# Moving the buffer of gathered expert rows, and what is ordered before the expert loop, in a graph and mixture-of-experts layer

## The edit

The buffer of gathered rows moves from byte 16384 to byte 0 of the arena, over the small tables. The last transposes of the gates, and the copies behind them, move from behind the expert loop to ahead of it, and TensorE waits for all of these copies before the loop. TensorE reads the place of a tile's weights at the head of a turn, reads its expert there too, and waits on `w_ready` before the second layer. GpSimd no longer waits for experts 0 to 2 ahead of its first loads, and signals them behind the first two issues.

```diff
--- before.py
+++ after.py
@@ -185,7 +185,7 @@
         xg_t = at(S + 4096, [2, KD, P])
         hg_t = at(S + 8192, [2, KF, P])
         y_sb = at(S + 10240, [2, D])
-        yg = at(4 * E_BASE, [2, NT, D])
+        yg = at(0, [2, NT, D])
 
         def small(k, *shape):
             return at(640 * k, list(shape))
@@ -597,9 +597,6 @@
                         out=xs, out_offset=bass.IndirectOffsetOnAxis(ap=slot[0:rows(t), k, t:t + 1], axis=0),
                         in_=x2n[0:rows(t), t, :], in_offset=None).then_inc(scattered, 16)
 
-            for e in range(3):
-                pool.wait_ge(ew_in[e], 16)
-                pool.sem_inc(w_ready, 1)
             pool.wait_ge(xg_in[1], 16)
             pool.wait_ge(mix_ps, NT)
             late = [3, 4, 5, 6, 7, 8, 12, 13, 14]
@@ -610,10 +607,10 @@
 
             load_next()
             load_next()
-            for e in range(3, EXP):
+            for e in range(EXP):
                 pool.wait_ge(ew_in[e], 16)
                 pool.sem_inc(w_ready, 1)
-                if late:
+                if e >= 3 and late:
                     load_next()
 
             pool.wait_ge(route_ready, 1)
@@ -765,6 +762,9 @@
                 act.wait_ge(xgt_ps[a], 1)
                 act.activation(xg_t[:, a, :, :], bank[4 + a][:, :].rearrange("p (k n) -> p k n", k=KD),
                                copy).then_inc(xgt_saved[a], 1)
+            for t in FC_TILES[-1]:
+                act.wait_ge(gt_ps, t + 1)
+                act.activation(gates_t[:, t * P:(t + 1) * P], bank[t % 2][0:EXP, 0:P], copy).then_inc(gt_saved, 1)
             act.wait_ge(eb1_in, 16)
             act.wait_ge(route_ready, 1)
             n = act.value_load(npair[0:1, 0:1], min_val=1, max_val=(MAXT - 3) // 2)
@@ -781,9 +781,6 @@
                     act.wait_ge(xgt_ps[a], j + 2)
                     act.activation(xg_t[:, a, :, :], bank[4 + a][:, :].rearrange("p (k n) -> p k n", k=KD),
                                    copy).then_inc(xgt_saved[a], 1)
-            for t in FC_TILES[-1]:
-                act.wait_ge(gt_ps, t + 1)
-                act.activation(gates_t[:, t * P:(t + 1) * P], bank[t % 2][0:EXP, 0:P], copy).then_inc(gt_saved, 1)
 
         @block.vector
         def _(dve):
@@ -1418,14 +1415,18 @@
 
             for f in range(len(FC_TILES) - 1):
                 turn_gates(f)
-            pe.wait_ge(route_ready, 1)
-            n = pe.value_load(npair[0:1, 0:1], min_val=1, max_val=(MAXT - 3) // 2)
             pe.wait_ge(x2_ready, NT)
             for a in range(2):
                 pe.wait_ge(xg_in[a], 16)
                 turn_rows(a)
+            turn_gates(len(FC_TILES) - 1)
+            pe.wait_ge(gt_saved, NT)
+            pe.wait_ge(route_ready, 1)
+            n = pe.value_load(npair[0:1, 0:1], min_val=1, max_val=(MAXT - 3) // 2)
             with pe.Fori(0, n) as j:
-                lies = []
+                e = [pe.value_load(te[0:1, bass.ds(2 * j + a, 1)], min_val=0, max_val=EXP - 1) for a in range(2)]
+                lies = [pe.value_load(lies_at[0:1, bass.ds(2 * j + a, 1)], min_val=expert_at(EXP - 1),
+                                      max_val=expert_at(0)) for a in range(2)]
                 for a in range(2):
                     pe.wait_ge(w1_ready[a], j + 1)
                     pe.wait_ge(xgt_saved[a], j + 1)
@@ -1436,12 +1437,11 @@
                                             xg_t[:, a, k, :], start=(k == 0), stop=(k == KD - 1),
                                             skip_group_check=True)
                     ins.then_inc(h_ps[a], 1)
-                    lies.append(pe.value_load(lies_at[0:1, bass.ds(2 * j + a, 1)], min_val=expert_at(EXP - 1),
-                                              max_val=expert_at(0)))
                 for a in range(2):
                     pe.wait_ge(xg_in[a], 16 * (j + 2))
                     turn_rows(a)
                 for a in range(2):
+                    pe.wait_ge(w_ready, e[a] + 1)
                     pe.wait_ge(hg_ready[a], j + 1)
                     pe.wait_ge(y_saved[a], j + 1)
                     for k in range(KF):
@@ -1450,11 +1450,9 @@
                                         start=(k == 0), stop=(k == KF - 1))
                     ins.then_inc(y_ps[a], 1)
 
-            turn_gates(len(FC_TILES) - 1)
             pe.wait_ge(b2_in, 16)
             for t in range(NT):
                 r = rows(t)
-                pe.wait_ge(gt_saved, NT if t >= 2 else t + 1)
                 if t >= 2:
                     pe.wait_ge(gb_added, t - 1)
                 pe.matmul(bank[2 + t % 2][0:r, :], gates_t[:, t * P:t * P + r], b2_sb[:, :],
```

## The program it belongs to

```python
logits = xt @ router_w.T + router_b
probs = softmax(logits)
topk_p, topk_i = lax.top_k(probs, 2)
gates = sum(onehot(topk_i, 16) * topk_p[..., None], axis=1)
for w1e, b1e, w2e, b2e, ge in experts:      # 16 experts, 512 -> 256 -> 512
    h = gelu(xt @ w1e.T + b1e)
    y = h @ w2e.T + b2e
    out += y * ge[:, None]
```

## Baseline

| | before |
|---|---|
| median of 3 runs | 777.12 us (773.8 to 778.85) |
| the profiled execution, its time and its span | 778.85 us, 777.1 us |
| TensorE matmul busy | 703.3 us (91%) |
| VectorE busy | 459.0 us (59%) |
| ScalarE busy | 232.6 us (30%) |
| GpSimd busy | 127.1 us (16%) |

### One profiled run, no edit

One profiled execution on the slowest core, in us unless ns is written; L12 is line 12 of the kernel. 1 busy time (PEld: TensorE's weight loads), 2 busy tenths in 40 slices (PEclk: granted clock), 3 DMA queues, 4 the chain that ended last, 5 costly groups with the idle time before them and its releaser, 6 DMA issues.

```text
span 777.1 us, 12138 instructions
## 1 busy us (share of the span) xinstructions
PE 703.3 (91%) x3759; PEld 455.4 (59%) x3760; DVE 459.0 (59%) x1388; ACT 232.6 (30%) x472; POOL 127.1 (16%) x191
## 2 busy tenths in 40 slices
PE   4888899999999999999999999999996498999944
PEld 2544455455555555555555788989784365777610
DVE  5537754378787797786864995353545322333346
ACT  2312311133233232332333343333242232534300
POOL 6054422000000000000000700020211210000064
PEclk9998999999999999999999999999997698999965
DMA  9600000071634607090645910010228696344466
GB/s 295 184 0 0 2 0 2 0 272 63 224 129 157 255 32 270 4 339 30 259 149 183 396 42 0 1 56 28 82 94 353 202 330 246 121 140 129 133 191 234
DMA packets 48883, 109.30 MB, mean 141 GB/s; under 512 B 6842, under 2 KB 6858, under 8 KB 46384
## 3 DMA queue, kind: packets, MB, share of 16 engines
q1 hardware_dynamic: 43616, 85.82, 30.8%
q0 software_dynamic: 4912, 20.60, 7.9%
q10 hardware_dynamic: 288, 2.10, 0.6%
HBM read 47.35 MB, written 61.16 MB: 140 GB/s over the span
## 4 chain that ended last, share of the span: by engine, by line
PE 77%; DMA 8%; DVE 5%; POOL 3%; issue 2%; ACT 2%; SPq 1%; POOLq 0%; DVEq 0%; ACTq 0%
PE bank L1287 12%; PE bank L1270 10%; PE bank L1325 7%; PE bank L1169 7%; PE bank L1206 7%; PE bank L1238 6%; PE bank L1382 6%; PE bank L1448 6%; PE bank L1434 5%; PE bank L1249 4%; PE bank L1310 4%; DMA arena<-slots 3%; DMA arena<-in_x 2%; POOL arena L627 2%; PE bank L1409 2%
## 5 line engine op out<-in xcount | busy, mean ns | idle before, releaser
L890 DVE TENSOR_SCALAR arena<-iota,arena 125x128 f16<-125x128 f16 x392 | 113.1, 289 | 43.3 <-PE bank L1169 32.1
L892 DVE TENSOR_SCALAR arena<-iota,arena 125x320 f16<-125x320 f16 x392 | 120.1, 306 | 0.0
L701 ACT ACTIVATE arena<-bank 128x416 f32<-128x416 f32 (+1 forms) x120 | 62.2, 518 | 154.9 <-PE bank L1270 151.9
L1287 PE MATMUL bank<-arena 128*64 128x416 f32 (+1 forms) x480 | 97.2, 525 | 0.9 <-DVE arena L931 0.9
L931 DVE TENSOR_SCALAR arena<-bank 128x416 f32<-128x416 f32 (+1 forms) x120 | 68.1, 589 | 49.1 <-PE bank L1270 49.0
L1238 PE MATMUL bank<-arena 128*128 128x416 f32 (+1 forms) x192 | 77.7, 555 | 3.0 <-DMA arena<-in_wqkv 1.6
L1169 PE MATMUL bank<-arena 125*128 125x320 f16 x392 | 72.0, 302 | 8.6 <-DVE arena L892 8.4
L1169 PEld LDWEIGHTS bank<-arena 125*128 125x128 f16 x392 | 32.4, 98 | 46.7 <-DVE arena L892 20.0
L1238 PEld LDWEIGHTS bank<-arena 128*128 128x128 f32 x192 | 38.3, 206 | 32.9 <-issue 28.7
L1434 PEld LDWEIGHTS bank<-arena 128*128 128x128 f32 x448 | 53.9, 197 | 6.2 <-issue 6.2
L1109 DVE COPY arena<-arena 128x1024 f32 x30 | 20.8, 694 | 60.1 <-issue 59.0
(11 more groups left out here) (228 smaller groups left out, 1173.0 us busy)
## 6 DMA issues: line engine op xcount, KB each, us to landing
slots<-arena SPq DMA_DIRECT2D x6, 5376.0 KB, 17.1
slots<-arena SPq DMA_DIRECT2D x2, 5120.0 KB, 16.5
arena<-in_ew POOLq DMA_DIRECT2D x9, 1024.0 KB, 8.3
arena<-slots SPq DMA_DIRECT2D x32, 256.0 KB, 2.8
slots<-arena SPq DMA_DIRECT2D x28, 256.0 KB, 2.0
arena<-in_ew SPq DMA_DIRECT2D x5, 1024.0 KB, 14.0
arena<-in_x SPq DMA_DIRECT2D x8, 512.0 KB, 7.1
arena<-in_gw SPq DMA_DIRECT2D x2, 2048.0 KB, 18.0
```

What stands on the lines that cost most here:

```text
L701: act.activation(probs[0:kt, s % NPB, 0, 0:n], bank[2 * (s % 2)][0:kt, 0:n], ACT.Relu).then_inc(p0_ready, 1)
L890: dve.tensor_scalar(ring[:, at_slot:at_slot + P], iota16[0:CE, 0:P], window_cols[:, i % WBUF, 1, k:k + 1], None, ALU.is_equal)
L892: dve.tensor_scalar(ring[:, at_slot + P:at_slot + OHW], iota16[0:CE, :], window_cols[:, i % WBUF, 0, k:k + 1], None, ALU.is_equal).then_in ...
L1287: ins = pe.matmul(bank[AV][DH * a:DH * a + DH, 0:n], v_sb[0:kt, t, h * DH:h * DH + DH], probs[0:kt, s % NPB, a, 0:n], start=(t == 0), stop ...
```

## Measured

The kernel now needs 0.77% more time.

| | before | after |
|---|---|---|
| median of 10 runs | 775.9 us (773.66 to 778.85) | 781.72 us (779.07 to 784.73) |
| the profiled execution, its time and its span | 778.85, 777.1 us | 778.04, 776.3 us |
| TensorE matmul busy | 703.3 us | 699.3 us |
| GpSimd busy | 127.1 us | 132.5 us |

The kernel after takes 1.0077 times the time of before, 95% interval [1.0057, 1.0096], some 5.8 us more. So the traces are read by stage, and the medians carry the sum.

A forecast was written before the change was run, and what follows sets the result against it. The prediction took TensorE to bound the undisturbed turns. It summed 777.1 us, 1 us for the start, 2 us for the loop's reads and 0 for the tail to 780 us, range 775 to 787.

The forecast's parts named there:

- The wait alone: TensorE's added wait on expert weights before the second layer: already implied by the copy of the first half of these weights.
- Where the kernel is bound: Undisturbed turns of the expert loop: TensorE is the bound, its second-layer and first-layer matmuls following with no gap.
- The reads: Head of each loop turn: four reads, 2.4 to 2.8 us, against about 3.2 us; 0 to 0.4 us over 13 turns, 2 us likeliest.
- strongest way to a slower kernel: Loop's head: a read with its branch takes longer, 0.6 us sticks out in each of 13 turns: 787 us; slower had chance 0.25.
- The start: Loop's start: first matmuls move from 612.80 to about 617.5 us; the next rows' transfer takes up most, about 1 us stays.
- The tail: Kernel's end: the gathered rows' place changes no transfer's size, and the gates' turn leaving the end wasn't on the path: 0.

## Afterwards

### Why the prediction came close, and which of its terms were off

The main cause of the 5.8 us (775.9 to 781.72 us, 1.0077 [1.0057, 1.0096]) is the two added register reads that TensorE's sequencer makes at the head of each turn of the expert loop, on top of the two that moved there. With the two older reads put back in their place, the two added ones and their wait left out, and all else of the change kept, the kernel took 776.19 us, 1.0022 of before [0.9999, 1.0045]. With the four reads and the wait alone in the kernel before it took 780.3 us, 1.0088 [1.0058, 1.0118]. With two reads at the head instead of four, again without the wait, it took 774.08 us, 0.9977 [0.9942, 1.0013]. (Each ratio is against executions of the kernel before in the same set, of median 774.18 us.) The wait alone wasn't run, but the trace bounds it: its own work is 32 ns twice a turn, and with it and without it the first read starts 0.7 us behind the second layer. The prediction had put it at nothing, as implied by the copy of the weights, and nothing in the traces speaks against that.

- **Where the kernel is bound.** The prediction held TensorE to be the limit of the undisturbed turns, 7.88 us each with no gap. That was so: every added gap went into the time, 5.7 us in the nine turns behind the expert loads (70.91 to 76.64 us).
- **The reads: the term that was mis-sized.** The prediction said that four reads take 2.4 to 2.8 us, that about 3.2 us are free for them, and that 0 to 0.4 us a turn sticks out, 2 us in all. Measured, in the turn whose second layer starts at 707.79 us: the array has 3.43 us of work, up to 711.22. The first read starts at 708.5, 0.7 us into it, since the last register work of these matmuls (707.9 us) and the loop's branch come first, and 0.3 us pass from the last read to the next matmul. So some 2.4 us are free, not 3.2: the prediction had left 0.2 us for issue and branch together. The reads run from 708.5 to 711.3 us, some 2.8 us, the top of its range. The array then stands idle for 0.39 us, and the 32 matmuls behind it take 3.81 us instead of 3.57. That is 0.63 us a turn, and 8.4 us in 13 turns where nothing hides it (measured in the kernel after with GpSimd's expert loads cut short: 110.84 us from the first to the last second layer, against 13 x 7.88 = 102.44). The prediction's strongest way to a slower kernel, 0.6 us in each turn, held for the turn and not for its total of 787 us; by its own terms that total is 777.1 + 1 + 13 x 0.6 = 785.9. The Trainium skill, Perfetto Trace Analysis, section Sequencer Loop, says that a sequencer pushes engine instructions into a queue but executes control instructions itself. By that a read would cost nothing while the queue still holds work, and time of the array once it is empty; the trace agrees, with 7.88 us a turn for two reads at the head and 8.51 us for four.
- **What the prediction left out.** It added the cost of all 13 turns to the time. In the first turns the expert loads hold back the transfers of rows, and slower turns need the rows later. In the profiled execution of before the first four turns took 39.29 us instead of 31.5; after, 34.21 us instead of 34.0. The profiled execution of before is 2.95 us above the median of its runs, so its usual loss is likely smaller; with the reads put back it was 5.6 us. When GpSimd's loads were cut to an eighth in both kernels (and all tiles used expert 0's weights), the one before took 766.29 us and the one after 780.4 us: 14.1 us apart instead of 5.8. So some 8 us of the change's cost hid behind the waits for rows: 4.6 of them are the later start, which the prediction had foreseen (below), and the rest is cost of the reads in the early turns, which it had not. The Trainium skill, Trainium Kernel Development and Optimization, section Key Constraints, says that transfers issued from SyncE, ScalarE and GpSimd all run on the same 16 engines and interleave. The trace agrees: SyncE's transfer of rows took 9.18 us beside GpSimd's expert loads, and 2.90 us ahead of them.
- **The start.** The prediction put the first matmuls 4.7 us later and kept 1 us of it, since the next rows arrive late in any case. Measured from the transposes of the second tile's rows: 5.2 us later, and 0.5 us left at the first second layer (12.20 us before, 12.72 after). That half a microsecond is within what executions differ: with GpSimd's release of the first experts put back into the kernel after, where the first matmuls start as late, it was 12.22. The mechanism was right. With short loads, where the rows are there at once, the same later start cost 5.1 us. The named reason was only partly right: with that release put back the first matmuls came no earlier (6.1 us behind the transposes in both) and the time was 780.54 us; TensorE's own reads set the start.
- **The tail.** Forecast 0. From the last second layer to the end it is 42.8 us before and 43.0 us after.

The sum of 780.0 us lay 1.7 us under the measured 781.72 because misses pulled against each other, and that is luck. The reads cost 8.4 us instead of 2, 6.4 more; the start cost 0.5 instead of 1; and as 8.4 + 0.5 = 8.9 us became 5.8 in the medians, the early turns gave back some 3 us. The sum also started from 777.1 us, 1.2 us above the median that more runs gave.

Open: how much of the waits a usual execution of the kernel before has, as there is one trace of it; what the added wait on the expert weights costs in a run of its own; and why the matmuls behind the gap take 0.24 us longer.

### What to carry to other kernels

A register read on an engine's own stream is free only while work queued ahead of it lasts; count the reads at a loop's head against the array time queued there, with the branch and the issue of the first instruction, and where the slack is a few tenths, take the cost as present. An index read only for a wait that another semaphore already implies is such a read: leave it out. Here VectorE waits for the same expert's load before its copy, and TensorE waits for that copy. And price a per-turn cost stage by stage: where turns wait for transfers it can be hidden in part or in whole, and a kernel with those waits taken away would show all of it.

### What the runs showed of the hardware

- One read of an index on TensorE's sequencer takes about 0.7 us in a row of four (0.30 us the load itself, the rest register work, an assertion and the gaps between them), and behind the gap that four of them left the matmuls took longer too: 32 took 3.81 us instead of 3.57, in each kernel with four reads.
- Idle time cost a second time here. In the kernel before TensorE waited some 3.5 us for rows, up to 651.79 us, and from 652 to 656 us the granted clock was 0.50, the lower of the two levels (1.2 of 2.4 GHz); the second-layer matmuls in that stretch took 5.17 us instead of 3.44. The gaps of 0.39 us in every turn of the kernel after left the clock at 1.00.
- Executions differ ahead of the loop as well: the second tile's transposes start at 611.89 us before and at 609.77 after, with the same work ahead of them but for the place of one register read, and the projections' matmuls took 77.7 us before and 74.5 after.
